# A graph layer whose counted nodes go from 75 to 25, with visits at fixed addresses

**Profile.** One profiled execution on the slowest core, in us unless ns is written; L12 is line 12 of the kernel. 1 busy time (PEld: TensorE's weight loads), 2 busy tenths in 40 slices (PEclk: granted clock), 3 DMA queues, 4 the chain that ended last, 5 costly groups with the idle time before them and its releaser, 6 DMA issues.

```text
span 1701.8 us, 35416 instructions
## 1 busy us (share of the span) xinstructions
PE 1400.2 (82%) x5839; PEld 799.0 (47%) x5840; DVE 889.0 (52%) x2539; ACT 422.5 (25%) x1300; POOL 555.4 (33%) x600
## 2 busy tenths in 40 slices
PE   2778887888888788887888738998699979997998
PEld 1546643444444444444444415565344454445555
DVE  8566466666665565655555358943620150004666
ACT  2311122222223232232333212311100140014433
POOL 3210077777776565554555540000000000000000
PEclk7699999999999999999999969999799999999999
DMA  3410044444443343332333320000000000001000
GB/s 98 124 30 1 1 120 132 130 130 131 132 130 108 103 115 103 102 96 83 98 97 94 87 56 1 1 0 28 2 0 0 0 0 0 0 0 49 13 24 25
DMA packets 41688, 103.94 MB, mean 61 GB/s; under 512 B 10754, under 2 KB 23945, under 8 KB 41565
## 3 DMA queue, kind: packets, MB, share of 16 engines
q0 software_dynamic: 25776, 86.40, 18.6%
q1 hardware_dynamic: 15789, 16.15, 3.3%
HBM read 96.75 MB, written 5.76 MB: 60 GB/s over the span
## 4 chain that ended last, share of the span: by engine, by line
PE 37%; issue 33%; DVE 11%; DMA 8%; POOL 3%; DVEq 3%; ACTq 2%; ACT 2%; POOLq 0%; SPq 0%
DMA mid<-h_table,slots 7%; PE bank L1552 7%; PE bank L1547 6%; PE bank L1825 3%; PE bank L1615 3%; PE bank L1627 3%; DVE mid L808 3%; POOL mid L501 3%; PE bank L1708 3%; PE bank L1579 2%; DVE low L898 2%; DVE low L895 2%; PE bank L1698 2%; DVEq L808 1%; PE bank L1806 1%
## 5 line engine op out<-in xcount | busy, mean ns | idle before, releaser
L501 POOL DMA_INDIRECT mid<-h_table,slots x527 | 505.1, 958 | 424.7 <-ACT slots L1196 316.5
L1552 PE MATMUL bank<-mid,rows 128*100 x1324 | 405.8, 388 | 0.0
L808 DVE TENSOR_SCALAR mid<-rows,low 128x500 uint16 x662 | 245.4, 371 | 239.3 <-PE bank L1547 180.6
L1547 PE MATMUL bank<-mid 128*128 x662 | 253.2, 382 | 138.5 <-DVE mid L808 80.9
L1779 PE MATMUL bank<-adj,mid 125*128 (+1 forms) x1200 | 257.3, 376 | 10.4 <-DVE mid L978 9.8
L811 DVE SCALAR_TENSOR_TENSOR rows<-node_no,dst_of,low 128x100 f32 (+1 forms) x662 | 212.6, 321 | 65.1 <-PE bank L1552 58.7
L1547 PEld LDWEIGHTS bank<-mid 128*128 x662 | 63.7, 96 | 329.4 <-issue 322.7
L1552 PEld LDWEIGHTS bank<-mid,rows 128*100 128x100 f32 x1324 | 178.8, 166 | 41.8 <-issue 5.5
L1779 PEld LDWEIGHTS bank<-adj,mid 125*128 (+1 forms) x1200 | 116.8, 97 | 150.4 <-DVE mid L978 10.1
L1196 ACT ACTIVATE slots<-src_of (+1 forms) x527 | 107.9, 205 | 319.7 <-PE bank L1552 202.5
L484 POOL TENSOR_TENSOR rstd<-veps,half 125x4 f32 (+1 forms) x20 | 20.4, 1018 | 324.5 <-DVE veps L595 324.5
(11 more groups left out here) (295 smaller groups left out, 1614.5 us busy)
## 6 DMA issues: line engine op xcount, KB each, us to landing
mid<-h_table,slots POOLq DMA_INDIRECT x527, 2.9
h_table<-adj SPq DMA_DIRECT2D x5, 560.0 KB
X<-in_x SPq DMA_DIRECT2D x5, 448.0 KB
out_dram<-X SPq DMA_DIRECT2D x5, 448.0 KB
mid<-in_L_ffn_w SPq DMA_DIRECT2D x2, 1024.0 KB
rows<-in_L_gnn_basis SPq DMA_DIRECT2D x1, 1024.0 KB
adj<-in_L_ffn_eW SPq DMA_DIRECT2D x1, 512.0 KB
adj<-in_L_ffn_eb SPq DMA_DIRECT2D x1, 500.0 KB
```

Source lines behind the costliest of these rows:

```text
L501: pool.indirect_dma_start(ring[:, u, :], None, h_table, bass.IndirectOffsetOnAxis(slots[:, u:u + 1], 0)).then_inc(gathered[u], 16)
L808: nc.vector.tensor_scalar(hot_key[:, bass.ds(at + u, 1), :].rearrange("p a n -> p (a n)"), key_win[:, deep, :], key_of[:, c], None, ALU.is ...
L1547: mm(bank[deep][:, 0:KEYS], ring16[:, at, 2 * D:2 * ROW].rearrange("p a n -> p (a n)"), hot_key[:, bass.ds(key_at + u, 1), :].rearrange("p ...
L1552: mm(bank[3 + deep][0:BW, 0:D], hot_rel[:, u, :], ring[:, at, 0:D].rearrange("p a n -> p (a n)"), start=new and u == 0, stop=True, skip_gr ...
```

**Starting point.**

- time, median of 3 runs: 1701.94 us (1700.7 to 1704.12)
- time of the profiled execution: 1703.46 us
- span of the profiled execution: 1701.8 us
- mean granted TensorE clock: 0.949
- busy: TensorE matmul, VectorE, GpSimd, ScalarE: 1400.2, 889.0, 555.4, 422.5 us
- count product of a visit (L1547): 662 matmuls, 253.2 us
- weighted product of a visit (L1552): 1324 matmul records, 405.8 us
- one-hots of a visit (L808 and L811): 245.4 and 212.6 us
- gathers (L501): 527, 505.1 us busy, 958 ns each
- counting products of the head (L1615): 260 matmuls, 69.7 us

**Task.**

```python
dst = minimum((2500 * uniform(80000) ** 2.0).astype(int32), 19999)   # sorted; low nodes have most edges
# layer 1: x = x + rgcn(layernorm(x)), 8 relations, 4 bases
W   = einsum('rb,bio->rio', comp, basis)
H   = einsum('ni,rio->nro', x, W)
agg = segment_sum(H[src, etypes], dst, num_segments=2500)
out = agg + x @ loop_weight + bias_param
# layer 2: top-k FFN; layer 3: two GIN convolutions over the same edges; layer 4: mixture of experts
```

**Patch.**

`FG`, the number of 25-node groups that are counted, goes from 3 to 1. That makes 5 counted groups in 2 sets (the second of 2 groups) in place of 15 in 5 sets, and 99 visited groups in place of 97. The sets' reductions, products and evictions move from the counting loop to the ends of the first visited groups, into bank 7. The packed words are loaded for five groups at once, not one ahead in each group. The one-hots of a group's first pair always lie in buffers 0 and 1 and those of every later pair in buffers 2 and 3, for both kinds (before, keys cycled through 4 buffers and weighted one-hots through 2). On TensorE the loop runs over the ring position itself, waits once for a pair's two gathers, and reads the ring through byte offsets; the one-hots are still waited for singly, each visit doing its count product and then its weighted product.

```diff
-FG = 3
+FG = 1
 HGP, HSL = 5, 3
 HGN = FG * GP // HGP
-HBN = HGN // HSL
+HBN = -(-HGN // HSL)
...
+        def tile_words(engine, g):
+            _, words = nc.values_load_multi_w_load_instructions(visit[0:1, bass.ds(g + VOFF, JT)], engines=[engine.engine],
+                                                                min_val=VISIT_MIN, max_val=VISIT_MAX)
+            return words
...
-            def hots(g, col, deep):
+            def hots(g, col, deep, base):
                 n = dve.snap(made, min_val=0, max_val=NGRP * PAD)
-                at = dve.snap((n >> 1) % 2 * 2, min_val=0, max_val=KBUF - 2)
+                behind = base + 1
                 for u in range(2):
                     c = bass.ds(col + u, 1)
-                    dve.wait_ge(key_used, n + (u + 1))
-                    nc.vector.tensor_scalar(hot_key[:, bass.ds(at + u, 1), :].rearrange("p a n -> p (a n)"), key_win[:, deep, :],
-                                            key_of[:, c], None, ALU.is_equal).then_inc(key_hot, 1)
-                    dve.wait_ge(used, n + (u + RING - 1))
+                    dve.wait_ge(key_used, n + (u + behind))
+                    nc.vector.tensor_scalar(hot_key[:, base + u, :], key_win[:, deep, :], key_of[:, c], None, ALU.is_equal).then_inc(key_hot, 1)
+                    dve.wait_ge(used, n + (u + behind + RING - KBUF))
                     nc.vector.scalar_tensor_tensor(
-                        out=hot_rel[:, u, :].rearrange("p (b n) -> p b n", b=NB),
+                        out=hot_rel[:, base + u, :].rearrange("p (b n) -> p b n", b=NB),
...
-            def two_visits(g, deep, new=False):
+            def pair_of_visits(g, deep, i, base, new=False):
                 n = pe.snap(summed, min_val=0, max_val=NGRP * PAD)
-                i = pe.snap(landed, min_val=RING - 4, max_val=RING + NGRP * PAD)
-                key_at = pe.snap((n >> 1) % 2 * 2, min_val=0, max_val=KBUF - 2)
+                pe.wait_ge(landed_ok, i + 2)
+                at = [pe.snap(i % RING * (4 * ROW), min_val=0, max_val=4 * (RING - 1) * ROW)]
+                pe.wait_ge(key_hot, n + 1)
+                at.append(pe.snap((i + 1) % RING * (4 * ROW), min_val=0, max_val=4 * (RING - 1) * ROW))
                 for u in range(2):
-                    at = bass.ds(pe.snap((i + u) % RING, min_val=0, max_val=RING - 1), 1)
-                    pe.wait_ge(landed_ok, i + (u + 1))
-                    pe.wait_ge(key_hot, n + (u + 1))
                     if new and u == 0:
                         pe.wait_ge(a_ev, g + 1)
-                    mm(bank[deep][:, 0:KEYS], ring16[:, at, 2 * D:2 * ROW]..., hot_key[:, bass.ds(key_at + u, 1), :]..., ...
+                    if u == 1:
+                        pe.wait_ge(key_hot, n + 2)
+                    mm(bank[deep][:, 0:KEYS], ring_bytes[:, bass.ds(at[u] + 4 * D, 2 * P)].bitcast(BF16), hot_key[:, base + u, :], ...
+                    pe.wait_ge(rel_hot, n + (u + 1))
                     if new and u == 0:
                         pe.wait_ge(z_ev, g + 1)
-                    pe.wait_ge(rel_hot, n + (u + 1))
-                    mm(bank[3 + deep][0:BW, 0:D], hot_rel[:, u, :], ring[:, at, 0:D]..., ...
+                    mm(bank[3 + deep][0:BW, 0:D], hot_rel[:, base + u, :], ring_bytes[:, bass.ds(at[u], 4 * D)].bitcast(F32), ...
                 pe.reg_add(summed, summed, 2)
-                pe.reg_add(landed, landed, 2)
...
-                two_visits(g, deep, True)
-                look_ahead(g + 1)
-                with pe.Fori(2, visits, 2):
-                    two_visits(g, deep)
+                i = pe.snap(landed, min_val=RING - 4, max_val=RING + NGRP * PAD)
+                pair_of_visits(g, deep, i, 0, True)
+                pe.reg_add(landed, landed, visits)
+                end = pe.snap(landed, min_val=RING, max_val=RING + NGRP * PAD)
+                with pe.Fori(i + 2, end, 2) as c:
+                    pair_of_visits(g, deep, c, 2)
...
-            head_products(HBN - 1)
-            head_basis(HBN - 1)
             pe.wait_ge(head_ev, 2 * HGN)
-            pe.wait_ge(hs_ev, KD * HBN)
...
+            for lane in range(HEAD):
+                if lane % JT == 0:
+                    words = tile_words(pe, lane)
+                if lane >= FG:
+                    group(0, 0, lane, (lane - FG) % DEEP, words[lane % JT])
+                    if lane - FG < 2 * HBN:
+                        (head_products, head_basis)[(lane - FG) % 2]((lane - FG) // 2)
```

More of the change, by code:

```diff
@@ L63 @@
 RELW = CJ * P // 2
-FG = 3
+FG = 1
 HGP, HSL = 5, 3
 HGN = FG * GP // HGP
-HBN = HGN // HSL
+HBN = -(-HGN // HSL)
 HBW = HSL * HGP
+HW = [min(HSL, HGN - b * HSL) * HGP for b in range(HBN)]
 HKEYS = NT * HGP * R
@@ L187, in gnn_ffn_kernel @@
         HEAD_AT, ROW_AT = FG * GP // 2 + 1, NH - ROW
-        STAGE = HEAD_AT + 2 * HBW * R
+        STAGE, COUNT_AT = HEAD_AT, ROW_AT - 2 * HBW * R
         def stage(first, count, words, parts=P, at=0):
-            assert STAGE + at + words <= ROW_AT
+            assert STAGE + at + words <= COUNT_AT
             return strips[0:parts, first:first + count, STAGE + at:STAGE + at + words]
         def stage1(s, words, parts=P, dt=None, at=0):
-            assert STAGE + at + words <= ROW_AT
+            assert STAGE + at + words <= COUNT_AT
             v = adj.t[0:parts, s * NH + STAGE + at:s * NH + STAGE + at + words]
@@ L201, in gnn_ffn_kernel @@
         rows_out16 = adj.anew().take(NT * NH, TP, BF16).rearrange("p (s n) -> p s n", s=NT)[:, :, 2 * ROW_AT:2 * NH]
-        count_of = [strips[0:TP, :, HEAD_AT + i * HBW * R:HEAD_AT + (i + 1) * HBW * R] for i in range(2)]
+        count_of = [strips[0:TP, :, COUNT_AT + i * HBW * R:COUNT_AT + (i + 1) * HBW * R] for i in range(2)]
         strips_i = adj.anew().take(NT * NH, P, I32).rearrange("p (s n) -> p s n", s=NT)
@@ L227, in gnn_ffn_kernel @@
         ring = mid.anew().take(RING * ROW).rearrange("p (u n) -> p u n", u=RING)
-        ring16 = mid.anew().take(RING * ROW, P, BF16).rearrange("p (u n) -> p u n", u=RING)
+        ring_bytes = mid.anew().take(RING * ROW, P, U8)
         hot_key = mid.take(KBUF * KEYS // 2, P, BF16).rearrange("p (u n) -> p u n", u=KBUF)
@@ L233, in gnn_ffn_kernel @@
         key_win = rows.take(DEEP * KEYS // 2, P, U16).rearrange("p (i n) -> p i n", i=DEEP)
-        hot_rel = rows.take(2 * BW).rearrange("p (u n) -> p u n", u=2)
+        hot_rel = rows.take(KBUF * BW).rearrange("p (u n) -> p u n", u=KBUF)
         zrow = low.anew(4448).take(DEEP * D, BW).rearrange("p (u n) -> p u n", u=DEEP)
@@ L783, in head_counts @@
             def head_counts(b):
-                dve.wait_ge(head_ev, 2 * HSL * (b + 1))
+                dve.wait_ge(head_ev, 2 * min(HSL * (b + 1), HGN))
                 with nc.allow_low_precision(reason="whole numbers of at most 254, tested by the row sums of the evictions"):
-                    nc.vector.tensor_reduce(AT[:, :, b * HBW:(b + 1) * HBW], count_of[b % 2].rearrange("p t (n r) -> p t n r", r=R),
+                    nc.vector.tensor_reduce(AT[:, :, b * HBW:b * HBW + HW[b]], count_of[b % 2][:, :, 0:HW[b] * R].rearrange("p t (n r) -> p t n r", r=R),
                                             AX, ALU.add).then_inc(head_red, 1)
@@ L794, in _ @@
                     head_hots(h, c)
-                if h % HSL == 0 and h:
-                    head_counts(h // HSL - 1)
-            head_counts(HBN - 1)
             dve.reg_mov(made, 0)
             dve.wait_ge(weight_ok, SETS)
-            def hots(g, col, deep):
+            def hots(g, col, deep, base):
                 n = dve.snap(made, min_val=0, max_val=NGRP * PAD)
-                at = dve.snap((n >> 1) % 2 * 2, min_val=0, max_val=KBUF - 2)
+                behind = base + 1
                 for u in range(2):
                     c = bass.ds(col + u, 1)
-                    dve.wait_ge(key_used, n + (u + 1))
-                    nc.vector.tensor_scalar(hot_key[:, bass.ds(at + u, 1), :].rearrange("p a n -> p (a n)"), key_win[:, deep, :],
-                                            key_of[:, c], None, ALU.is_equal).then_inc(key_hot, 1)
-                    dve.wait_ge(used, n + (u + RING - 1))
+                    dve.wait_ge(key_used, n + (u + behind))
+                    nc.vector.tensor_scalar(hot_key[:, base + u, :], key_win[:, deep, :], key_of[:, c], None, ALU.is_equal).then_inc(key_hot, 1)
+                    dve.wait_ge(used, n + (u + behind + RING - KBUF))
                     nc.vector.scalar_tensor_tensor(
-                        out=hot_rel[:, u, :].rearrange("p (b n) -> p b n", b=NB),
+                        out=hot_rel[:, base + u, :].rearrange("p (b n) -> p b n", b=NB),
                         in0=node_no[:, bass.ds(g * GP, GP)].unsqueeze(1).to_broadcast([P, NB, GP]), scalar=dst_of[:, c],
@@ L820, in add_sum, with hot_lane @@
                 nc.vector.tensor_tensor(xt, xt, bank[7][0:TP, 0:D], ALU.add).then_inc(agg_read, 1)
[L822 to L827, removed]
+            def hot_lane(at, tile, lane, deep, v):
```

(100 more changed lines are left out.)

1 line of the change is left out of this document (removed).

**Outcome.** The edit saved 3.9% of the run time.

| | before | after |
|---|---|---|
| time, median | 1701.33 us | 1635.88 us (1633.32 to 1639.29) |
| ratio to before, 95% interval | | 0.9613 (0.9590 to 0.9637) |
| time of the profiled execution | 1703.46 us | 1633.32 us |
| span of the profiled execution | 1701.8 us | 1631.6 us |
| mean granted TensorE clock | 0.949 | 0.937 |

A forecast was written before the change was run, and what follows sets the result against it. Three stretches had their own limits: the head's counting, GpSimd's gathers in the dense visits, TensorE's gaps in the sparse ones. The terms -84 + 58 - 50 = -76 us gave 1626 us, between 1588 and 1662.

The forecast's parts named there:

- The earlier start: Head: with ten counted groups gone and products moved behind the visits, visits start near 128 us, not 212.4: about 84 us less.
- the moved 8.7 us products: Dense visits: the two head products (2 x 8.7 us) fall into TensorE's slack; on the other side, stalled visits cost 20 us.
- The chunks that changed sides: Dense visits: 50 nodes changing sides bring some 46 more chunks, each a 1.25 us gather on GpSimd: about 58 us more.
- no shorter visit code helps here: Dense visits: GpSimd's gathers set the pace, not TensorE, so shorter visit code cannot lower the added 58 us.
- The sparse groups: Sparse visits, from about 512 us: one load for five groups and fixed addresses save 0.6 to 0.8 us a group, about 50 us.
- the load of the look-ahead word plus register work: Sparse groups: the prediction's reading of TensorE's 0.92 us idle before a group's second pair, against 0.30 us before the third.

**Why the prediction was right, with one reason that was wrong.**

The prediction said 1626 us, 76 less, from three terms, and 65.5 less were measured. Two of the terms held. The third came out at its size by luck, for another reason than the one given, and a small one was missing.

The main cause of the outcome is in two parts. With the cut from 75 to 25 counted nodes alone, under the old visit code, the kernel took 1684.1 us (22.5 less); with the new visit code alone it took 1654.5 us (52.1 less).

- **The earlier start.** 84 us less was forecast for the ten dropped groups of counted nodes and the moved products, and the first visit starts 80.7 us earlier (131.7 us, 212.4 before; the row at 212.4, read in the prediction as a weighted visit, is that visit's count product). That the moved 8.7 us products would hardly stall the visits held too: from the first visit to group 15 the kernel took 59.9 us more, 1.9 more than the added chunks were forecast to cost.
- **The chunks that changed sides.** 58 us more was forecast, as 46 chunks at GpSimd's 1.25 us a gather, and these 59.9 us are what came. That no shorter visit code helps here was right: from the first visit to group 15 the kernel with the cut in counted nodes alone took 228.0 us with the old visit code, and the whole change 228.3. With the new visit code alone, 112 gathers filled 140 us of the groups from 3 to 15, and 111 in the kernel before.
- **The sparse groups.** 50 us less was forecast and 54.3 less measured, but the step that named the reason failed. It read the 0.92 us before a group's second pair as the load of the look-ahead word plus register work, and expected one load for five groups, with fixed addresses, to save 0.6 to 0.8 us a group. The load for five groups costs time: with each group's word loaded in its own group again, and all else of the change in place, the kernel took 1610.6 us, a ratio of 0.9437 against 0.9613. The sparse groups then took 503.7 us, where the whole change takes 528.9 and the kernel before took 583.2. So the addresses and the register work gave about 79 us, and the five-word load took 25 of them back; that the two leave 54 where 50 were forecast is luck. The single load lies beside matmuls in every recorded case, before (0.30 us each) as with the new code. What made the gap was the register work that comes on top: counted in the traces, TensorE's gaps of 0.7 to 1.5 us in the sparse groups fell from 65 to 20 with the load still in each group, and with one key address back in a register on TensorE they were 63 again. A load for five groups beside the old register work was not run.
- **What the 79 us are.** For the most part they are instructions of TensorE's own sequencer. A pair of visits took 1.76 us before, with 12 records of the sequencer, and 1.43 us, with 9, when the one-hots have fixed addresses and the ring is read through byte offsets (medians in the first groups). From the kernel with one word per group, putting all of TensorE's old register work back gave 1681.4 us, all of the gain lost but what the head gives (1684.1). In the trace of that kernel 20 of 22 pairs at the start of the visits show no stop of more than 0.07 us between the records of the sequencer and its weight loads. The key address alone in a register, one more instruction for each count product, gave 1641.7. The ring's registers alone, tried with the five-word load in place, cost nothing: 10 records and 1.45 us a pair. So the parts do not add: up to some 10 records a pair nothing is lost, and 11 and 12 are paid for. VectorE's key address in a register gave 1622.6 us: VectorE is close behind, with 1.38 us of one-hots in each pair. Two weighted buffers in place of four changed nothing (1610.7).

The Trainium skill's page "Perfetto Trace Analysis", section "Sequencer Loop", says that a sequencer reads its instructions one by one, pushes those of the engine into a queue and carries out control instructions itself. The trace agrees: one load of five words ran for 1.24 us beside matmuls that had been queued before it, and the 2.48 us without a matmul that followed were filled with register instructions and range tests.

- **The term that was missing.** The part behind the last group grew by 4.9 us. Gathers are done in whole laps of 17 slots, 527 (31 laps) before and 578 (34 laps) after; 9 of them came after the last count product before, and 15 after (slots of the last lap that no visit needs). GpSimd loads the small constants of the next layer only when it is through, and VectorE waits for them longer; of the waits after the last group in the kernel after:

```profile
DVE mid L856 <- DMA br_col<-in_L_ffn_br: 25.9, 1, 25.9
```

In the kernel before this wait was 19.3 us. It goes with the laps: with the cut in counted nodes alone (34 laps) it was 26.0 us, and with the new visit code alone (31 laps) 19.6. But it is not the whole of this part: with the new visit code alone the part behind the last group grew by 8.3 us with no lap more, and there TensorE was at its lower clock for 106.1 us of it, against 92.5 in the kernel before and 95.7 in the kernel after. Why that differs is open.

Measured against the forecast of 76 us, the start gave 3.3 less, the added chunks cost 1.9 more, the part behind the last group 4.9, and the sparse groups gave 4.3 more, which makes the 70.2 us between the profiled executions. The rest of the way to 65.5 is that the profiled execution before was 2.1 us above its median and the one after 2.6 us below.

**What to carry to other kernels.**

Where matmuls are as short as here (0.2 to 0.4 us each), count the instructions that an engine's own sequencer has to go through for a pass of the loop: an address taken from a register is one, and a fixed address is none. Such time looks like a wait in the profile: here a gap that stayed the same from pass to pass, while the bracket behind it changed from VectorE to SyncE, was the sequencer's, and of none of the engines it named. Gathering small loads into one is no gain where the single ones lie behind queued matmuls and the large one, with the register instructions that it brings, outlasts the queue.

**What the runs showed of the hardware.**

- One more register instruction for each count product, two for a pair, cost about 31 us over the kernel, from 1610.6 to 1641.7 us; the records of these instructions are about 0.1 us long each. With 9, 10, 11 and 12 records of TensorE's sequencer in a pair of visits, a pair in the first groups took 1.43, 1.45, 1.55 and 1.74 us.
- A load of one word into registers took 0.30 us on TensorE's sequencer and one of five words 1.24 us, mostly beside queued matmuls; what the five words needed after it left the array idle for 1.7 to 2.5 us.
- Behind group 15 TensorE had 16 gaps of 1.6 us and more with the five-word load: 14 of 1.7 to 2.5 us, and two of about 6 us in places where TensorE has gaps of 3.1 and 3.7 us with one word a group too. After ten of the 16, eight of them among the 14, the granted clock fell to the lower level (1.2 GHz) for a while: it was 0.69 on average from 788 to 792 us, after a gap that ended at 786.9. Over the sparse groups the granted clock was 0.96 with the five-word load and 0.99 with one word a group, and the same matmuls kept TensorE busy for 461.6 and 448.3 us, so the load cost more than its own gaps.
